# All loops of a five-engine graph kernel written out as straight code

## The edit

Every `with eng.Fori(a, b) as i:` becomes `for i in range(a, b):`, more than thirty places on all five engines. The index is then a constant when the program is built: the body is written out for each value, thresholds and addresses are constants, a wait for a constant can ride on the instruction that needs it, and register arithmetic and branches are gone. The instructions that work on data, their order on each engine, the buffers and the semaphores are the same. Window numbers are loaded into registers as before.

The program grows. Counting all instructions with the separate waits, DVE has 35,954 (before 5,518), PE 24,111 (4,356), ACT 4,137 (1,392), POOL 9,178 (2,413), SP 856 (668). What DVE executes for a turn of the sums in layers 1 to 4: 32 instructions on data and 98 of the sequencer before, 32 and 40 now; in layer 0 52 and 127 before, 52 and 72 now. PE executes 32 products and some 11 sequencer instructions a turn before, 32 and 8 now; each product is a MATMUL with its LDWEIGHTS, twice, in the trace.

```diff
@@ -212,7 +212,7 @@
                 hold(dve)
                 nc.vector.tensor_copy(self.start[0:parts, ds(w + j, 1)],
                                       rank[j][:, n_t - 1:n_t]).then_inc(self.link, 1)
-        with dve.Fori(0, NT // 2) as i:
+        for i in range(0, NT // 2):
             placed(i * 2, 2)
         placed(NT - 1, 1)
         dve.wait_ge(self.link, START + before + NT * per)
...
@@ -341,10 +341,10 @@
 
         self._matrices(nc, dve, it0, 0, 0, edge_terms)
         if more_turns:
-            with dve.Fori(0, more_turns) as i:
+            for i in range(0, more_turns):
                 turn(i, False)
                 more(i)
-        with dve.Fori(more_turns, turns - 1) as i:
+        for i in range(more_turns, turns - 1):
             turn(i, False)
         turn(turns - 1, True)
 
...
@@ -514,7 +514,7 @@
         E = self.E
         dve.wait_ge(self.loaded[0], self.FIRST)
         hold(dve)
-        with dve.Fori(0, NG) as g:
+        for g in range(0, NG):
             dve.wait_ge(self.base_here, (g + 1) * 16)
             for e in range(E):
                 for s in range(GT):
...
@@ -866,7 +866,7 @@
 
     def dve(self, nc, dve):
         sh, n = self.sh, self.COLS
-        with dve.Fori(0, self.pairs) as i:
+        for i in range(0, self.pairs):
             for j in range(2):
                 dve.wait_ge(self.counted, START + i * 2 + (j + 1))
                 hold(dve)
...
@@ -1019,7 +1019,7 @@
             if l:
                 normalise(l)
             clear(l)
-            with act.Fori(0, self.g.turns) as i:
+            for i in range(0, self.g.turns):
                 for s in range(S):
                     self.g.act_set(nc, act, l * self.g.turns + i, i, s)
             for b in range(U):
...
@@ -1042,7 +1042,7 @@
             for n in range(3):
                 pool.wait_ge(self.stored[n], START + (l + 1) * (self.STORED[n] * 16))
             hold(pool)
-            with pool.Fori(0, self.g.turns) as i:
+            for i in range(0, self.g.turns):
                 for s in range(S):
                     self.g.pool_set(nc, pool, l * self.g.turns + i, s)
             if l + 1 < LAYERS:
...
@@ -1098,11 +1098,11 @@
             nodes(l)
             if l:
                 pe.wait_ge(self.ew_kept, START + l + 1)
-            with pe.Fori(0, self.TILES) as i:
+            for i in range(0, self.TILES):
                 for s in range(S):
                     self.a.pe_set(nc, pe, l * self.g.turns + i, s, l == 0)
                 own(l, i)
-            with pe.Fori(self.TILES, self.g.turns) as i:
+            for i in range(self.TILES, self.g.turns):
                 for s in range(S):
                     self.a.pe_set(nc, pe, l * self.g.turns + i, s, l == 0)
             if l == 0:
...
@@ -1339,12 +1339,12 @@
         sp.wait_ge(self.rows_ready, START + 1)
         hold(sp)
         sp.dma_start(self.table.rearrange("(t p) w -> p t w", p=P), self.row).then_inc(self.stored, 16)
-        with sp.Fori(0, NG) as g:
+        for g in range(0, NG):
             for e in range(self.EARLY):
                 sp.wait_ge(self.y_kept, START + (self.unit(g, e) + 1) * GT)
                 hold(sp)
                 sp.dma_start(group_rows(self.ys[e], g), self.keep).then_inc(self.y_stored, 16)
-        with sp.Fori(0, NG) as g:
+        for g in range(0, NG):
             sp.wait_ge(self.y_kept, START + (self.unit(g, self.EARLY) + 1) * GT)
             hold(sp)
             sp.dma_start(group_rows(self.ys[self.EARLY], g), self.keep).then_inc(self.y_stored, 16)
...
@@ -1429,7 +1429,7 @@
                 experts(g, self.pieces(j))
                 if not last or j + 2 < self.PER:
                     lift(g, j + 2)
-        with act.Fori(0, NG - 1) as g:
+        for g in range(0, NG - 1):
             turn(g, False)
         turn(NG - 1, True)
 
...
```

38 lines of the change are left out of this document (19 added, 19 removed).

## The program it belongs to

```python
edge_index = jnp.stack([src, dst])                      # 100000 edges, 6250 nodes
# 1: first sums: agg = segment_sum(x[col] * edge_weight, row); relu((x + agg) @ W1 + b1) @ W2 + b2
x = x + _L0_gnn_ref(_layernorm(x), edge_index, edge_weight, W1, b1, W2, b2)
# 2: a mixture of 8 experts (256 wide), the best 2 of each node weighted by a softmax router
x = x + _L0_ffn_ref(_layernorm(x)[None], router_w, w1, b1, w2, b2)[0]
# 3: five message-passing layers: norm[e] = dinv[row] * dinv[col];
#    agg = segment_sum(norm * (h[row] + edge terms of 4 attributes), col)
#    h = batchnorm(relu(concat([h, agg]) @ mlp_w[l] + mlp_b[l])), relu between layers
x = x + _L1_gnn_ref(_layernorm(x), edge_index, edge_attr_4, mlp_w, ...)
# 4: graph attention (4 heads x 4 experts) whose scores choose 2 of 4 experts (512 wide) per node
x = x + _L1_ffn_ref(_layernorm(x)[None], W_gat, att_src, att_dst, ...)
```

## Baseline

| | us |
|---|---|
| timed runs, median of 3 | 14316.38 |
| their lowest and highest | 14275.82, 14320.24 |
| the profiled execution | 14220.56 |
| its span, first to last instruction | 14218.8 |

### Profiler output for the unedited kernel

How to read it: one execution, slowest core, us unless ns; L and a number is a source line. 1 busy time by engine, 2 the same in 40 slices (tenths; PEclk the granted TensorE clock), 3 DMA queues, 4 the chain that set the end, 5 groups by cost and what they waited for, 6 DMA issues and landing times. The chain is left out here.

```text
span 14218.8 us, 158198 instructions
## 1 busy us (share of the span) xinstructions
PE 7586.1 (53%) x34918; PEld 5503.2 (39%) x34919; DVE 6529.1 (46%) x18936; ACT 1314.3 (9%) x3588; POOL 7369.4 (52%) x7692
## 2 busy tenths in 40 slices
PE   0002355552139677765655465555554655378877
PEld 0002344431026444444544344444443444233355
DVE  7336544411015356654444344434443444345566
ACT  0000000001001100001000100010001000123342
POOL 5772466635740255564666566656665666445400
PEclk9999866675569788877776777677776766578988
DMA  1000233211000133322333233323332333211203
GB/s 58 20 1 1 71 91 91 82 43 48 2 7 21 57 81 83 82 73 63 88 87 87 67 87 87 87 69 86 88 87 67 85 88 87 58 21 21 23 11 102
DMA packets 518785, 873.35 MB, mean 61 GB/s; under 512 B 180375, under 2 KB 355656, under 8 KB 517579
## 3 DMA queue, kind: packets, MB, share of 16 engines
q0 software_dynamic: 323968, 674.90, 18.6%
q1 hardware_dynamic: 194635, 196.60, 4.4%
HBM read 771.76 MB, written 105.62 MB: 62 GB/s over the span
## 5 line engine op out<-in xcount | busy, mean ns | idle before, releaser
L308 POOL DMA_INDIRECT p_layers_place<-nodesC,p_layers_idx x4160 | 3942.5, 948 | 2937.6 <-issue 1573.7
L393 PE MATMUL p_layers_bank<-p_layers_hots,p_layers_place 128*128 128x128 f32 x16640 | 3366.7, 362 | 2863.4 <-DVE agg L379 1513.9
L393 PEld LDWEIGHTS p_layers_bank<-p_layers_hots,p_layers_place 128*128 128x128 f32 x16640 | 2869.0, 257 | 3452.7 <-issue 1933.9
L379 DVE TENSOR_TENSOR agg<-agg,p_layers_bank 128x256 f32 x4160 | 1751.5, 421 | 2282.3 <-issue 858.9
L369 DVE TENSOR_SCALAR p_layers_hots<-iota,p_msg_edges 128x128 f32<-128x128 f32 x3328 | 997.6, 363 | 759.9 <-issue 599.8
L308 POOL DMA_INDIRECT p_gather_rows<-xn,p_gather_idx x832 | 788.3, 947 | 822.7 <-ACT p_gather_idx L302 578.6
L263 POOL DMA_INDIRECT listC<-h x782 | 777.1, 994 | 526.1 <-issue 253.0
L393 PE MATMUL p_agg_bank<-p_agg_hot,p_gather_rows 128*128 128x128 f32 x3328 | 685.9, 374 | 594.2 <-DVE agg L379 372.9
L263 POOL DMA_INDIRECT listA<-h x782 | 812.7, 1039 | 344.4 <-issue 341.0
L263 POOL DMA_INDIRECT listD<-recD,rowD x512 | 493.1, 963 | 785.3 <-issue 785.3
L393 PEld LDWEIGHTS p_agg_bank<-p_agg_hot,p_gather_rows 128*128 128x128 f32 x3328 | 602.8, 271 | 677.9 <-issue 373.6
(11 more groups left out here) (387 smaller groups left out, 8125.2 us busy)
## 6 DMA issues: line engine op xcount, KB each, us to landing
p_layers_place<-nodesC,p_layers_idx POOLq DMA_INDIRECT x4160
nodesC<-p_layers_place SPq DMA_DIRECT2D x24, 896.0 KB, 4.7
part_y<-rows SPq DMA_DIRECT2D x21, 896.0 KB
agg<-part_y SPq DMA_DIRECT2D x18, 896.0 KB, 10.3
p_gather_rows<-xn,p_gather_idx POOLq DMA_INDIRECT x832
x<-p_ffn_acc SPq DMA_DIRECT2D x14, 896.0 KB, 4.1
listA<-h POOLq DMA_INDIRECT x782
listC<-h POOLq DMA_INDIRECT x782
```

The costliest lines, as they stand in the source:

```text
L308: nc.gpsimd.indirect_dma_start(out=self.rows[s][:, u, :], out_offset=None, in_=self.table, in_offset=bass.IndirectOffsetOnAxis(ap=self.idx ...
L379: nc.vector.tensor_tensor(to, to, prod, ALU.add).then_inc(self.added[u], 1)
L393: ins = nc.tensor.matmul(self.bank[u][:, f * P:(f + 1) * P], self.g.rows[s][:, u, f * P:(f + 1) * P], self.hot[s][:, u, :], start=True, st ...
```

## On the chip

New time over old: 0.972, so faster.

The changed kernel takes 13909.52 us (median of 4 runs, 13862.27 to 13924.25), the kernel before 14306.77 (4 runs, 14275.82 to 14320.24): a ratio of 0.972, 95% interval 0.9691 to 0.9748. The prediction was 13,490 us, range 12,900 to 14,160. The direction was right and the time lies in the range, but the gain is 397 us where 826 were expected.

What follows compares the result with a forecast made beforehand. It took POOL's pauses in the edge sums, from DVE's slow register instructions and PE's late counts, as the bound. Terms -686, -45, -80, -15 sum to -826: 13,395 us profiled, 13,490 as median, range 12,900 to 14,160.

Steps and rivals of the forecast that it cites:

- Sums over the edges, -686: Six gather passes, 312 turns: fewer sequencer instructions shorten POOL's pauses by 2.2 us a turn, 686 us in all.
- the prediction's own sign: Profile check on the passes: some 1160 us each if the forecast holds, near 1275 if PE keeps them slow.
- DVE alone: Sums over the edges: DVE's sequencer instructions alone set POOL's pause, so the change gains 3.1 us a turn.
- shared: Sums over the edges: DVE's and PE's instructions share one resource that sets the pause, gain 1.3 us a turn.
- PE alone: Rival for the sums: PE's late count sets the pause, gain 0.1 us a turn, 14,145 us in all; chance 0.18.
- Sort and degrees, -45: Sort of list C ends some 360 us earlier, but the degree pass behind it keeps most: 45 us gained.
- Mixture, 0: Mixture stage: PE's products are what is slow beside POOL's scatter and the change leaves them, so no gain.
- Attention, -80: Attention: 29 us from stalls at pass 1's loop turns, 51 from fewer sequencer instructions in both passes.
- The rest, -15: First sort, norms and other feed-forward stages: PE or DVE work on data sets them, so only 15 us gained.
- The 96 us from the profiled execution to the median: Whole kernel: timed median lies 96 us over the profiled execution, added to 13,395 to forecast the median.
- The floor of POOL: Rival for the passes: POOL never runs dry, all 1494 us of pauses go, 12,680 us; chance 0.12.
- The fetch: Rival, whole kernel: the grown program's 760 more instruction packets stall engines, 15,010 us at 2 us each; chance 0.10.

Runs made afterwards that it cites:

- rest_straight: The changed kernel with the loops of the sums over edges put back, all else straight: 14180.85 us, ratio 0.9908 to the kernel before.
- two_sets: The changed kernel with ACT filling indices later, so POOL runs at most 2 sets ahead instead of 4: 14277.38 us, ratio 1.0067 to the kernel before.
- half_straight: The changed kernel with one PE product a chunk instead of two, sums coming out transposed: 13709.77 us, ratio 0.9578 to the kernel before.
- sums_dve: The kernel before with only DVE's two loops of the sums over edges written out: 13967.01 us, ratio 0.9849, on another chip.
- set_counts: The changed kernel with PE raising its count once a set, by 4, instead of with every chunk: 14047.92 us, ratio 0.9816 to the kernel before.
- three_sets: The changed kernel with ACT filling indices later, so POOL runs at most 3 sets ahead instead of 4: 13739.59 us, ratio 0.9691 to the kernel before.
- paced_mid: The changed kernel with a POOL memset of 170 elements a lane ahead of each gather, step 1.37 us: 13811.18 us, ratio 0.9647 to the kernel before.
- paced_more: The changed kernel with a POOL memset of 320 elements a lane ahead of each gather, step 1.49 us: 13682.81 us, ratio 0.9648 to the kernel before.

## Afterwards

### Why the prediction was right and wrong, point by point

- **What bounds the kernel: right in kind.** Six passes in which no engine is full, POOL pausing for ACT, ACT for PE's count, and a slow stretch of DVE and PE that ends with the pause. All of it stands in the trace of after as well.
- **Sums over the edges, -686: the step that failed, a term mis-sized.** The passes gave -169 (-262 against rest_straight), 0.5 to 0.8 us a turn where 2.2 were taken, between the bounds of 0 and -1494. (The prediction took the last three passes to be as long as layer 1; they take 1277 to 1283 us, so all six are 7757 and not 7734, which changes little.) The step was that the pause is proportional to the sequencer instructions that 20 us of gathers leave over, at the sort's price of 1.4 us each. It isn't. In layer 1 of the kernel before only 290 of 4073 register instructions and branches of DVE took more than 0.65 us, 274 us in all; with all of these gone the pass is 20 us shorter, and DVE waits for PE's counts instead. Three points had fitted the proportion (4.5 us a turn, 6.3 in layer 0, and zero at the fast rate), but the last was put in by assumption. What the runs show in its place is a mean rate: 1.51 us a gather with DVE's loops gone, 1.49 to 1.50 at the slower steps of POOL up to 1.49, and 1.53 with the loops. The pauses make up the difference to POOL's step, and the rarer they are the longer: 2.2 us after 7.6 gathers (two_sets), 2.6 after 9.5 (before), 2.8 to 3.0 after 11.1 to 11.9 (after), 3.0 to 3.3 after 14.6 to 15.1 (half_straight). At any step of POOL that I tried no more than 1273.7 - 1239 = 35 us a pass were to be had. By the prediction's own sign (1160 us a pass for the forecast, 1275 for PE) the 1254 us lie near PE.
- **DVE against PE: the choice was half right.** I took the middle of "DVE alone", -3.1 a turn, and "shared", -1.3. sums_dve shows that the gain is DVE's alone; its size, 0.5, is nearer to the case of PE alone (0.1), my rival at 14,145, though halving PE's products didn't open the passes either. The measured time lies between forecast and rival, nearer the rival.
- **Sort and degrees, -45: right, -34.** List C was over at 725 (750 said), and the degree pass kept its waits of 41.6 us until POOL's scatter was over at 1168.
- **Mixture, 0: right.** The same 10.32 us a tile.
- **Attention, -80: right, -78** for all behind the last gather of layer 4. The stall at its loop's turn is gone: "issue" ahead of L1630 fell from 23.8 to 0.6 us.
- **The rest, -15:** -8 between the first sums and layer 0, -7 in the gaps between layers, which the prediction had no term for. That they came out so small is partly luck: a gap takes 121 to 161 us, by what is left open where its pass ends.
- **The 96 us from the profiled execution to the median** was wrong to carry over as if it belonged to the kernel. It is how that one execution lay to its sample: for after it is -15. The median of before also lies 115 to 123 us lower on two other chips. Like for like, from profiled to profiled execution, the forecast of -826 met -296.
- **Rivals.** The floor of POOL (12,680) asks for a pass of 1040 us, which no run came near. The fetch (15,010) wasn't there: 685 packets instead of 182 (940 were expected), and no stall in the passes. By the Trainium skill, "Runtime: NRT & Kernel Launch" (Instruction fetch mechanics), a sequential refill is mostly hidden; this trace agrees, also beside a full stream of gathers.

What stays open: what sets the 1.49 us. It isn't DVE's loops, which are gone (sums_dve), PE's number of products beyond 0.04 us (half_straight), the number of its counts (set_counts), nor the room in front of POOL (three_sets). Nor is it the way of the rows, the rival put on record with paced_mid: in the trace's records of single transfers a gather is 32 packets of data and 16 of 4 bytes, and its last one is over 2.4 us after POOL's instruction begins, in before, after and paced_more, for the first gather of a burst as for the tenth. The rows then lie there: DVE adds a chunk 15.4 us (median, layer 1 of after) behind their landing, 18.4 us before the change and 5.2 in paced_more. What comes late is PE's count. In the stretch of layer 1 shown above it is there 0.43 us after a chunk's last product begins while additions follow every 0.6 us (7111.27, 7112.12), and 3.15 and 2.83 us after it in the slow part (7119.14, 7123.70). What holds counts and register instructions back while POOL's transfers run isn't shown. Narrower rows or fewer rows a gather were not tried.
